# Two heads side by side in two 64-column tiles of the array, in place of zero-padded 128-column weights

## The diff under test

The `pOB` matmuls take 64 weight columns (128 to 191 of V) and write 64 partitions each: head 0 the lower half, head 1 the upper. The matmuls of the two heads alternate. V loses its columns 192 to 319, with the memset, the two copies per image and the semaphore `v_ready` that served them; `sum_v` waits for `vl_done` instead.

```diff
-        V = sb("V", [R, 2, 2, 2, 320], F16)
+        V = sb("V", [R, 2, 2, 2, E], F16)
...
                 if q == 0:
-                    pe.wait_ge(v_ready, 2 * (at.t + 1))
+                    pe.wait_ge(vl_done, at.t + 1)
...
-                for hd in (0, 1):
-                    c = 128 + 64 * hd
-                    for n, (vp, pp) in enumerate(terms):
-                        pe.matmul(pOB[:, 0:TOK], V[:, at.par, vp, 0, c:c + 128], PT[:, p, pp, hd, 0:TOK],
-                                  start=(hd == 0 and n == 0), stop=False)
-                    for n, (vp, pp) in enumerate(terms):
-                        mm = pe.matmul(pOB[:, R:TOK], V[:, at.par, vp, 1, c:c + 128], PT[:, p, pp, hd, TOK:3 * R],
-                                       start=False, stop=(hd == 1 and n == 2))
+                for n, (vp, pp) in enumerate(terms):
+                    for hd in (0, 1):
+                        pe.matmul(pOB[64 * hd:64 * hd + 64, 0:TOK], V[:, at.par, vp, 0, 128:E], PT[:, p, pp, hd, 0:TOK],
+                                  start=(n == 0), stop=False)
+                for n, (vp, pp) in enumerate(terms):
+                    for hd in (0, 1):
+                        mm = pe.matmul(pOB[64 * hd:64 * hd + 64, R:TOK], V[:, at.par, vp, 1, 128:E], PT[:, p, pp, hd, TOK:3 * R],
+                                       start=False, stop=(n == 2))
                 mm.then_inc(ot_done, 1)
...
-                        po.tensor_copy(V[:, up.par, 0, :, 0:E], V32[:]).then_inc(vh_done, 1)
-                        po.tensor_copy(V[:, up.par, 0, :, 256:320], V32[:, :, 128:E]).then_inc(v_ready, 1)
-                    if main and s == 0:
-                        wait_first(po, vl_done, at.t + 1)
-                        po.tensor_copy(V[:, at.par, 1, :, 256:320], V[:, at.par, 1, :, 128:E]).then_inc(v_ready, 1)
+                        po.tensor_copy(V[:, up.par, 0], V32[:]).then_inc(vh_done, 1)
```

More of the change, by code:

```diff
@@ L238, in build @@
         vl_done = sem("vl_done")
-        v_ready = sem("v_ready")
         xtp_done = sem("xtp_done")
@@ L1104, in step @@
                         ve.wait_ge(vh_done, up.t + 1)
-                        ve.tensor_tensor(V[:, up.par, 1, :, 0:E], V32[:], V[:, up.par, 0, :, 0:E], ALU.subtract).then_inc(vl_done, 1)
+                        ve.tensor_tensor(V[:, up.par, 1], V32[:], V[:, up.par, 0], ALU.subtract).then_inc(vl_done, 1)
                     if prev2:
@@ L1263, in _ @@
             own(select(before[:], ALU.is_ge, 1.0, 0, 1, -1, R))
-            own(po.memset(V[:], 0.0))
             own(po.iota(iotai[:, 0:8], pattern=[[1, 8]], base=0, channel_multiplier=0))
```

## The computation

```python
xn = _layernorm(x, ln_w)
avg_wte = jnp.mean(wte, axis=0)
Q = xn[:, None, :, :] * W_qk[None, :, None, :]
attn = jnp.einsum('bhse,bhte->bhst', Q, Q) / math.sqrt(eb)
attn = jnp.where(causal[None, None], attn, -jnp.inf)
attn = jax.nn.softmax(attn, axis=-1)
Vv = xn[:, None, :, :] - avg_wte[None, None, None, :]
out = jnp.einsum('bhst,bhte->bhse', attn, Vv)      # the value sum; Vv is the same for all heads
out = out * N_reg[None, None, :, None]
out = out.transpose(0, 2, 1, 3).reshape(xb, sb, H * eb)
out = out @ W_o.T
```

## Baseline

| | |
|---|---|
| median of 3 runs | 3938.65 us (3937.82 to 3949.26) |
| profiled execution | 3948.49 us, span 3946.7 us |
| busy over the span | PE 89%, PEld 76%, DVE 74%, ACT 69%, POOL 57% |
| `pOB` matmuls in the trace | L634 x2304, L637 x2304, each with a weight load |
| `pOA` matmuls in the trace | L627 x1152, L629 x1152 |
| GpSimd copies of V's last 64 columns | L1325 x64 (median 315 ns), L1328 x64 (median 279 ns) |
| value sum in the trace | 253 to 2868 us |

### One profiled run, no edit

How to read it: one execution, slowest core, us unless ns; L and a number is a source line. 1 busy time by engine, 2 the same in 40 slices (tenths; PEclk the granted TensorE clock), 3 DMA queues, 4 the chain that set the end, 5 groups by cost and what they waited for, 6 DMA issues and landing times.

```text
span 3946.7 us, 114125 instructions
## 1 busy us (share of the span) xinstructions
PE 3531.4 (89%) x34976; PEld 2998.7 (76%) x34976; DVE 2914.9 (74%) x10920; ACT 2704.1 (69%) x8224; POOL 2231.8 (57%) x4063
## 2 busy tenths in 40 slices
PE   4489999999999999999999999999979999999994
PEld 2278888888888888888888888889846666666663
DVE  4469999988999999998899898989944444444431
ACT  1158888878888888887788888878735455455542
POOL 0036566665665656665566566656646666566664
PEclk8689999999999999999999999999989999999997
DMA  6682112112121111211212112111023333333334
GB/s 196 221 296 66 45 35 52 35 40 47 35 52 35 42 45 35 52 35 37 49 35 48 39 35 52 35 36 38 16 48 64 60 58 60 58 64 60 61 54 123
DMA packets 209004, 245.99 MB, mean 62 GB/s; under 512 B 37897, under 2 KB 188346, under 8 KB 204666
## 3 DMA queue, kind: packets, MB, share of 16 engines
q1 hardware_dynamic: 155258, 195.48, 17.9%
q0 software_dynamic: 53248, 43.84, 7.7%
HBM read 161.21 MB, written 87.61 MB: 63 GB/s over the span
## 4 chain that ended last, share of the span: by engine, by line
PE 35%; DVE 27%; issue 18%; POOL 11%; ACT 3%; DMA 2%; DVEq 1%; SPq 1%; POOLq 1%; ACTq 0%
POOL SUM L1375 7%; PE banks L650 7%; PE banks L606 5%; PE banks L588 4%; DVE PT L1018 4%; PE banks L542 4%; DVE L L1010 3%; DVE banks L996 3%; PE banks L745 3%; PE banks L614 3%; DVE L L1007 2%; PE banks L634 2%; PE banks L627 2%; DVE OT L1180 2%; DVE nm L996 1%
## 5 line engine op out<-in xcount | busy, mean ns | idle before, releaser
L1288 POOL TENSOR_SCALAR P<-P,rinv,nreg 98x98 f32<-98x98 f32 (+1 forms) x1536 | 806.0, 533 | 782.5 <-DVE rinv L1035 779.2
L1375 POOL DMA_INDIRECT SUM<-stream,desti x320 | 523.0, 1634 | 352.6 <-issue 337.8
L650 PE MATMUL banks<-wo,OT 128*98 128x192 f16 x6912 | 642.7, 248 | 20.3 <-DVE OT L1180 19.8
L852 ACT ACTIVATE P<-banks,nm 98x98 f32<-98x98 f32 (+1 forms) x1536 | 569.0, 376 | 132.7 <-DVE nm L996 129.1
L606 PE MATMUL banks<-XT,L 128*98 128x98 f16 (+1 forms) x7680 | 633.6, 230 | 1.9 <-DVE L L1010 1.9
L833 ACT ACTIVATE L<-xT,q 128x196 f16<-128x196 f32 x1536 | 617.7, 452 | 9.5
L650 PEld LDWEIGHTS banks<-wo,OT 128*98 128x98 f16 x6912 | 586.0, 125 | 40.4 <-DVE OT L1180 34.1
L542 PE MATMUL banks<-zT,w13t 128*128 128x490 f16 x2560 | 575.6, 372 | 19.3 <-DVE w2t L978 11.5
L588 PE MATMUL banks<-wtok,X 96*98 96x192 f32 x2048 | 546.9, 376 | 0.7 <-DVE hbuf L1079 0.7
L1200 DVE TENSOR_TENSOR raw<-banks,raw 128x490 f32<-128x490 f32 x256 | 171.2, 669 | 483.2 <-ACT raw L893 477.0
L606 PEld LDWEIGHTS banks<-XT,L 128*98 128x98 f16 x7680 | 520.0, 126 | 2.9 <-DVE L L1010 2.3
(11 more groups left out here) (194 smaller groups left out, 6576.0 us busy)
## 6 DMA issues: line engine op xcount, KB each, us to landing
X<-x SPq DMA_DIRECT2D x384, 189.0 KB, 3.9
stream<-L_attn_wte SPq DMA_DIRECT2D x28, 1344.0 KB, 8.2
BUF<-empty SPq DMA_DIRECT2D x64, 375.2 KB
rows<-BUF SPq DMA_DIRECT2D x64, 375.2 KB
SUM<-hout SPq DMA_DIRECT2D x64, 147.0 KB
out<-SUM SPq DMA_DIRECT2D x8, 1176.0 KB, 18.0
r<-L_ffn_w SPq DMA_DIRECT2D x64, 96.0 KB
SUM<-stream,desti POOLq DMA_INDIRECT x320, 3.4
```

Source lines behind the costliest of these rows:

```text
L650: mm = pe.matmul(o, OT[:, p, op, k, R * half:R * half + R], wo[:, wp, 3 * q + k, :], start=(q == 0 and half == 0 and k == 0 and (op, wp) = ...
L852: sc.activation(P[:, h % 4, cols], banks[0:R, h % 2, cols], ACT.Exp, bias=nm[:, h % 2, half:half + 1], scale=-1.0, accum_out=sums[:, h % 4 ...
L1288: po.tensor_scalar(P[:, h % 4, cols], P[:, h % 4, cols], rinv[:, h % 4, half:half + 1], nreg[:, half:half + 1], ALU.mult, ALU.mult).then_i ...
L1375: po.indirect_dma_start(SUM, bass.IndirectOffsetOnAxis(ap=desti[:, pc, m, :], axis=0), yout[:, pc, m, :], None, bounds_check=N + CHUNK - 1 ...
```

## Expected

TensorE was taken to bound the attention stage, busy 2077 of 2200 us. 148 us less TensorE, minus some 30 for weight loads, leaves about 120; four fifths, near 98, counted, giving 3840 us, range 3795 to 3930.

## Measured

Run time went up by 0.63%.

The changed kernel took 3966.3 us (median of 5 runs, 3963.06 to 3974.08), the kernel before 3941.54 us beside it (5 runs). The ratio is 1.0063, 95% interval 1.0043 to 1.0083: slower by 0.6%. The profiled execution took 3963.06 us, its span is 3961.2 us.

A forecast was written before the change was run, and what follows sets the result against it.

The forecast's parts named there:

- The two heads stream together: Value sum's third tile: both heads' column halves stream at once, so 0.77 us per pair becomes about 0.385, 148 us less TensorE.
- Changing the array's shape is nearly free: Switching TensorE to 64 columns around the third tile seems cheap, judged from 64-column transposes; no price in the sum.
- Its rival with two drains: Third tile: halves don't stream together, each pair pays two 0.16 us drains, adding 123 us, about 4060 us; slower given 0.13.
- Narrower weight loads cost some 30 us: Third tile's 64-column weight loads hide less well, taking some 30 us off the 148 us saved.
- Four fifths pass on to the time: Attention stage: about four fifths of the 120 us of saved TensorE time, near 98 us, shortens the kernel.
- The GpSimd copies are off the path: The removed GpSimd copies of V, 0.6 us per image, are off the path.

## Afterwards

### Why the prediction was wrong

It forecast 3840 us, with 77% for faster. The outcome was 3966.3 us beside 3941.54, slower by 0.6%. Three of its steps failed: it had no term for the clock, it put the change of the array's shape at nothing, and it took four fifths of the saved TensorE time to reach the end.

**The main cause of the slowdown is the clock, which no term of the sum held.** At each turn of the two-image loop TensorE stands idle for some 2.5 us, and after some of these turns its clock goes to half for 3 to 14 us. In the profiled executions the kernel before had 5 such falls in the attention stage, the changed one 13. Each stretches an image by about 4.3 us, 33 us more in all, which outweighs the 13 us that the images without a fall give back. Filling the idle time of the turn with four unused matmuls removed every fall and took the changed kernel from 3966.3 us (ratio 1.0063 to the kernel before) to 3929.52 us (ratio 0.9997), although it has more to do; in the kernel before the same filler left no fall either.

The half-array matmuls are not what brings the falls. The changed kernel with one unused 316-column matmul added per pair of heads, which puts the turns 81.94 us apart in place of 81.40 (81.83 in the kernel before), had 2 falls and took 3935.71 us, ratio 1.0007. The kernel before with the same addition, all full-array, had 17. The change shortened the way from turn to turn by 0.4 us; that this new rhythm is what raised the number of falls is the reading that fits these runs, and how it does so isn't shown. As far as these runs show, the slowdown belongs to the length of this loop and not to the form of the matmuls.

**The two heads stream together: right.** The last 64 rows of both heads (`pOB`) were to take one head's time. Their six 196-column matmuls start in pairs 3 to 7 ns apart, and the group takes 368 ns from first to last in place of 721.

**Changing the array's shape is nearly free: wrong.** The prediction took this from fp32 transposes into 64 partitions between wide ones, and its sum priced it at nothing. The transposes were read rightly: at full clock the first into 64 partitions starts a median 84 ns after the last wide one and the next wide one 84 ns after the last of them, the same as between two of one shape. They don't stand for matmuls with a 64-column weight. In the changed kernel the way into the 64-column tiles costs 91 ns (178 in place of 87) and the way out 90 (137 in place of 47), and the first score matmul behind it holds up the second by another 36. With two more changes per pair the step grew by a further 227 ns, and with a matmul ahead of the group that writes the same bank the way in still costs 91. The Trainium skill, in "TensorEngine Tiling (Array Packing)", section Key Properties, says that a change of the tiling mode drains TensorE. The trace agrees, at about 0.09 us per change; the prediction cited this and set it aside. Its rival with two drains had 0.32 us per pair, where the trace shows 0.22, the held-up score matmul included. What was left per pair is 134 ns, 384 x 0.134 = 51 us in place of about 120.

**Narrower weight loads cost some 30 us: too much.** The group's 368 ns stand against 336 from the first to the last matmul of one head before, so loads and starts cost 32 ns per pair, 384 x 0.032 = 12 us. The Trainium skill, in "TensorEngine Tiling (Array Packing)", section Restrictions, says that column tiling disables fast weight load. In the trace a 64-column load lasts 109 ns and a 128-column one 97, which fits.

**Four fifths pass on to the time: wrong.** With 0.80 us less of TensorE per image, images without a turn went from 39.79 to 39.53 us, a third. With head 1's six wide matmuls left out, 2.31 us less per image, they went to 39.22, a quarter. The prediction had read TensorE's matmuls as following each other without a gap, and the other 9% of VectorE's time as room. But between 400 and 2600 us of the kernel before TensorE was idle for 123 us: 57 at the turns, and the rest ahead of a few matmuls in each image that wait for what another engine writes. After the change two of these waits grew, in the same stretch (waits of PE: us in total, times, longest us; two lines before, then two after):

```profile
PE banks L703 <- DVE XT L1101: 18.5, 53, 0.4
PE banks L614 <- DVE PT L1018: 10.2, 54, 0.2
PE banks L702 <- DVE XT L1100: 24.3, 53, 0.6
PE banks L613 <- DVE PT L1017: 17.3, 53, 0.4
```

In images without a turn four places, one of each per image, give the account. From one start to the next, the mean distance ahead of the transposes that wait for VectorE's `XT` went from 762 to 882 ns, ahead of the transposes of probabilities that wait for its `PT` from 389 to 518, ahead of one projection from 177 to 309, and ahead of one more transpose of probabilities from 188 to 327. That is 0.52 us of the 0.80 given back as waits. Where the falls were taken away from both kernels, by the filled turn, the change was worth 20.2 us (3949.72 against 3929.52), not 98.

**The GpSimd copies are off the path: nothing speaks against it.** GpSimd was 60% busy between 400 and 2600 us before; the copies alone weren't taken out.

What stays open: how the distance of the turns comes to decide how often the clock falls, if it does. Length of the idle time alone doesn't order the kernels (2.49 us gave 5 falls in one and 17 in another). In part open is why the kernel before with one term of `pOB` left out (head 1's low-probability term) was slower than before, 3947.93 against 3932.76 us. Its images with a turn took 0.35 us longer, about 10 us in all, because TensorE's jump took a median 4.13 us in place of 3.56, and its other images gave 8 back. Its executions were also granted a lower clock, a median 0.968 over the span against 0.972 to 0.973. At the 0.45 us that a microsecond at half clock cost in its trace, that makes some 15 us, an estimate, and about the rest. Why its jump took longer stays open.

### What to carry to other kernels

A change to one group of matmuls also changes the length of the loop around it. Where TensorE idles for microseconds at a loop turn, look at the granted clock right behind each turn, in stretches of some 10 us and not in the slices of the profile page, and in several executions, and fill that idle time before judging a saving of under 1%. Count a change of the array's shape as a cost at both ends of a group, and ask of saved TensorE time how much of it the other engines' order of work lets through; here it was a third.

### What the runs showed of the hardware

- TensorE's own jump back took a median 3.56 us in the kernel before, those of the four other engines 0.07 us or less. At each of the 28 turns 16 matmuls still start after it has begun, so that only 2.5 us of it show. The Trainium skill, "Runtime: NRT & Kernel Launch", section Instruction fetch mechanics, says that a taken branch to code outside of what is loaded has to wait for its fetch; the long jump fits that.
- Leaving out six matmuls per pair gave the turn a second stop of 2.5 us inside its first three matmuls and a fall of the clock at all 28 turns: 4044.26 us for less work. Less work on an engine isn't always less time.
- Falls can lock in with the loop: in the changed kernel nine of the twelve distances from one fall to the next are 167.2 or 167.3 us, two turns and the fall's own delay, and one more is 163.8.
- The kernel before with its turn filled took 3949.72 us, 17.5 us more than without it (3932.23): its images with a turn took 0.81 us longer, 23 us over 28 turns, and a usual execution without the filler has few falls to remove. Where falls are few the filler costs more than it saves.
